# Second cross attention of a Perceiver block: its loop turned from key tiles to query tiles, with the exponentials transposed by DMA

## The chip, the cores and the metric

The program runs on one core of one Trainium2 chip. The metric is the time of one execution on the device in microseconds (us), less is better. Matrix products run on TensorE (PE), element-wise work on VectorE (DVE), ScalarE (ACT) and GpSimd (POOL); every DMA of this program is issued by SyncE, whose queue the profile calls SP or SPq.

## The reference, cut to what matters

The program computes six blocks one after the other (cross attention, self attention, experts, and the same again), each added to `x`. The change concerns the fourth, `L1_xattn`, for 8 samples with 64 queries and 1601 context rows of 192 numbers each:

```python
H, DH = 16, 64
xn = layer_norm(x, g_x, b_x)
cn = layer_norm(context, g_c, b_c)
q = (xn @ Wq).reshape(B, N, H, DH).transpose(0, 2, 1, 3)
k = (cn @ Wk).reshape(B, M, H, DH).transpose(0, 2, 1, 3)
v = (cn @ Wv).reshape(B, M, H, DH).transpose(0, 2, 1, 3)
sim = jnp.einsum('bhid,bhjd->bhij', q, k) * scale
attn = jax.nn.softmax(sim, axis=-1)
out = jnp.einsum('bhij,bhjd->bhid', attn, v)
out = out.transpose(0, 2, 1, 3).reshape(B, N, INNER)
return out @ Wo
```

The kernel folds `Wk` into the queries, so that a sample has 16 x 64 = 1024 folded queries of 192 numbers, which are multiplied with the normalised context itself; the weighted sum is taken over the same context, and `Wv` is applied behind the loop.

## The kernel before, in words

All of this is in `stage_l1_cross`, in three blocks. The first block makes the folded queries (`qAh`, `qAl`, `qSB`, `q5`: float16 high and low parts of both halves of the 192 numbers) and prepares the context of sample 0. The second block is the loop over the 8 samples (`b`). The third takes the sums on.

Each sample's context is 13 tiles (`KT`) of 128 keys, the last with 65 (`TAIL`). `c16` holds a tile row by row as float16 high and low parts (`ch`, `cl`), `ct` the same turned, so that the 192 numbers lie on the partitions. The tiles of the next sample are made beside the loop: DVE `stage0` (mean and variance, L2612, L2614), POOL `root` (L2624, L2626), DVE `stage1` (L2619), ACT (L2968), DVE `stage2` (L2982, L2983), then SP turns the tile with one transposing DMA (L2851). SP also loads the next contexts (`load_context`, L273), in two parts per sample.

In the loop before, one step is a key tile `n` with one half `c` of the 1024 queries. `score` (L2903) puts keys on the partitions and 512 queries on the free axis, in 5 passes of 512 columns. ACT takes the exponential twice, once to float32 and once to float16 (`exp`, L2952 and L2953), DVE makes the low half (`lo_half`, L2997), and `weigh` (L2917, L2919, L2921) multiplies those tiles, which already have the keys on the partitions, with the context: 3 products for each of 8 query groups of 128. The 8 groups add up in four banks (`psO`) over all 13 key tiles.

Since the keys lie on the partitions, a query's largest score can't be read along the free axis. So the kernel makes every sample's scores a second time, approximately, with the queries on the partitions: `side` (L2880), 2 passes of 128 columns for each of 13 x 8 blocks, and DVE reduces them (`take`, L2990). For sample 0 the first block does this (`maxima`, L2709, and `take_maxima`, L2788), for samples 1 to 7 the loop of the sample before. The negative maximum goes into the scores as row 65 of the last pass (`spread_shift`, L2890; `c5`, `q5`).

Each engine has its own instruction list, worked off in order; counting semaphores join them. Nothing reorders the lists, so the order is that of the loops in the code.

## Time and profile before

| what | us |
|---|---|
| runs: median of 3 (lowest to highest) | 1546.14 (1543.6 to 1546.62) |
| the profiled execution, its own time | 1548.14 |
| its span on the core | 1546.1 |
| PE busy | 1385.0 (90%) |
| DVE busy | 1008.9 (65%) |
| ACT busy | 761.4 (49%) |
| POOL busy | 266.1 (17%) |

The span runs from the first to the last instruction of the core. Busy shares are of the whole span, over stages with different limits. Issuing a DMA does not count as busy, so SP has no row here; how long it issues is read from its own timeline.

### The profile page before, as it was taken

What the parts mean: (1) busy time and instruction counts of PE and PEld (TensorE: products, weight loads), DVE (VectorE), ACT (ScalarE), POOL (GpSimd) and SP (SyncE); (2) the same over time, 40 slices, a digit from 0 to 9 for tenths busy, and PEclk for the clock granted to TensorE, in tenths of its full rate; (3) what the DMA queues carried; (4) which work ended last, traced back from release to release, by engine and by line L of the source; (5) the groups of instructions that cost most, each with busy time, mean ns of one, the idle gap of its engine ahead of it and who ended that gap; (6) DMA issues with size and microseconds to landing.
All of it is one profiled execution on the core that took longest, in us unless ns stands there. A gap on an engine that the chain in (4) does not pass through costs nothing. (4 is left out here: it accounts for less than half of the span.)

```text
span 1546.1 us, 40157 instructions
## 1 busy us (share of the span) xinstructions
PE 1385.0 (90%) x16479; PEld 1053.7 (68%) x16479; DVE 1008.9 (65%) x2345; ACT 761.4 (49%) x1417; POOL 266.1 (17%) x384
## 2 busy tenths in 40 slices
PE   6999999978967888799999999999998897975798
PEld 4887878845555764477777777777766445765697
DVE  6676766535758738686877778687633246668964
ACT  5676767624426426355555555555453143434521
POOL 3223232203420000021121212112100021110000
PEclk9999999977989999899999999999999899987999
DMA  4113311001036311021212112120004011205400
GB/s 141 50 51 114 96 50 51 7 19 28 22 111 200 116 45 34 1 48 29 50 27 52 42 27 50 30 58 19 17 1 164 5 49 28 89 36 178 150 2 15
DMA packets 93551, 89.03 MB, mean 58 GB/s; under 512 B 47048, under 2 KB 75020, under 8 KB 93372
## 3 DMA queue, kind: packets, MB, share of 16 engines
q1 hardware_dynamic: 93372, 86.48, 19.1%
q8 instruction: 133, 2.18, 0.6%
q14 instruction: 46, 0.38, 0.1%
HBM read 71.86 MB, written 0.52 MB: 47 GB/s over the span
## 5 line engine op out<-in xcount | busy, mean ns | idle before, releaser
L2952 ACT ACTIVATE y<-l1x_psS_loop 128x512 f32<-128x512 f32 (+1 forms) x208 | 124.1, 597 | 215.2 <-PE l1x_psS_loop L2903 211.0
L2917 PE MATMUL l1x_psO_loop<-l1x_c,l1x_eh 128*128 128x193 f16 (+1 forms) x832 | 206.3, 248 | 0.0
L2921 PE MATMUL l1x_psO_loop<-l1x_c,l1x_el 128*128 128x193 f16 (+1 forms) x832 | 206.2, 248 | 0.0
L2919 PE MATMUL l1x_psO_loop<-l1x_c,l1x_eh 128*128 128x192 f16 (+1 forms) x832 | 205.6, 247 | 0.0
L2997 DVE TENSOR_TENSOR l1x_el<-y,l1x_eh 128x512 f16<-128x512 f32 (+1 forms) x208 | 141.5, 683 | 67.6 <-ACT l1x_eh L2953 65.7
L2990 DVE TENSOR_REDUCE l1x_tops<-l1x_psM_loop 128x4 f32<-128x512 f32 (+1 forms) x182 | 120.6, 669 | 53.8 <-PE l1x_psM_loop L2880 53.1
L2903 PE MATMUL l1x_psS_loop<-l1x_qAh,region 128*128 128x512 f16 (+1 forms) x416 | 124.9, 382 | 3.5 <-ACT l1x_eh L2953 2.2
L2953 ACT ACTIVATE l1x_eh<-l1x_psS_loop 128x512 f16<-128x512 f32 (+1 forms) x208 | 123.0, 591 | 0.0
L714 ACT ACTIVATE l0x_e<-l0x_psS,l0x_rn 128x1024 f32<-128x1024 f32 x104 | 110.6, 1110 | 11.8 <-PE l0x_psS L577 9.5
L2624 POOL TENSOR_SCALAR l1x_rstd<-l1x_aggr 128x1 f32<-128x1 f32 x91 | 29.9, 329 | 406.2 <-DVE l1x_aggr L2614 405.8
L2880 PE MATMUL l1x_psM_loop<-region,l1x_qAh 128*128 128x128 f16 (+1 forms) x728 | 98.4, 217 | 0.0
L2880 PE MATMUL l1x_psM_loop<-region,l1x_qSB 128*128 128x128 f16 (+1 forms) x728 | 98.2, 217 | 0.0
L2919 PEld LDWEIGHTS l1x_psO_loop<-l1x_c,l1x_eh 128*128 128x128 f16 (+1 forms) x832 | 82.3, 99 | 8.2
L2917 PEld LDWEIGHTS l1x_psO_loop<-l1x_c,l1x_eh 128*128 128x128 f16 (+1 forms) x832 | 82.0, 99 | 7.9
L489 POOL TENSOR_TENSOR l0x_rn<-l0x_kss,minus_half 128x2 f32<-128x2 f32 x52 | 45.7, 879 | 211.9 <-DVE l0x_kss L771 211.9
L2921 PEld LDWEIGHTS l1x_psO_loop<-l1x_c,l1x_el 128*128 128x128 f16 (+1 forms) x832 | 81.4, 98 | 0.0
L702 ACT ACTIVATE l0x_ksq<-l0x_psP 128x256 f32<-128x256 f32 x104 | 39.8, 382 | 83.6 <-PE l0x_psP L550 82.6
L2903 PE MATMUL l1x_psS_loop<-l1x_q,region 65*128 65x512 f16 (+1 forms) x208 | 79.5, 382 | 0.0
L2903 PE MATMUL l1x_psS_loop<-l1x_qAl,region 128*128 128x512 f16 (+1 forms) x208 | 79.2, 381 | 0.0
L2903 PE MATMUL l1x_psS_loop<-l1x_qSB,region 128*128 128x512 f16 (+1 forms) x208 | 79.1, 380 | 0.0
L2880 PEld LDWEIGHTS l1x_psM_loop<-region,l1x_qAh 128*128 128x128 f16 x728 | 70.1, 98 | 10.7
L577 PE MATMUL l0x_psS<-l0x_qb,l0x_kh 64*128 64x256 f16 x832 | 77.1, 270 | 0.0
(507 smaller groups left out, 3872.1 us busy)
## 6 DMA issues: line engine op xcount, KB each, us to landing
region<-in_c_l_experts SPq DMA_DIRECT2D x32, 512.0 KB, 4.9
region<-in_c_l_experts SPq DMA_DIRECT2D x36, 384.0 KB, 3.9
region<-in_c_ctx SPq DMA_DIRECT2D x8, 672.0 KB, 4.9
...
```

The source lines that it names most:

```text
L489: pool.tensor_tensor(rn[:, at], kss[:, at], core.minus_half[:, 0:2], ALU.pow).then_inc(rnorms, 1)
L577: ins = pe.matmul(psS[:, g % 2, a, c * HQ * N:(c + 1) * HQ * N], k[part, g % 4, cols], qb[part, g // KT, q, c, :, :].rearrange("p h q -> p ...
L714: act.activation(e32[:, g % 4, :], psS[:, g % 2, :, :].rearrange("p a n -> p (a n)"), ACT.Exp, scale=rn[:, g % 4:g % 4 + 1]).then_inc(expe ...
L2880: ins = pe.matmul(ps[:, g * P:g * P + keys], q[:, j, cols], ct[:, slot, m, x * P:x * P + keys], start=(i == 0), stop=(i == 1))
L2903: ins = pe.matmul(psS[0:keys, c * 512:(c + 1) * 512], x[0:rows, s, n, k:k + keys], q[0:rows, bass.ds(b, 1), c * 512:(c + 1) * 512].rearran ...
L2917: pe.matmul(psO[:, o:o + VW], eh[0:keys, e, cols], ch[0:keys, s, n, ONE:LO], start=first, stop=False, skip_group_check=True)
L2919: pe.matmul(psO[:, o + 1:o + VW], eh[0:keys, e, cols], cl[0:keys, s, n, :], start=False, stop=False, skip_group_check=True)
L2921: ins = pe.matmul(psO[:, o:o + VW], el[0:keys, e, cols], ch[0:keys, s, n, ONE:LO], start=False, stop=(n == KT - 1), skip_group_check=True)
L2952: act.activation(e32[0:keys, c, :], ps, ACT.Exp)
L2953: act.activation(eh[0:keys, e, c * 512:(c + 1) * 512], ps, ACT.Exp).then_inc(exped.sem, 1)
L2990: dve.tensor_reduce(tops[:, 4 * c:4 * c + 4, m], bM.bank(job)[:, :].rearrange("p (g k) -> p g k", k=P)[:, :, 0:keys], AX.X, ALU.max).then_ ...
L2997: dve.tensor_tensor(el[0:keys, e, c * 512:(c + 1) * 512], e32[0:keys, c, :], eh[0:keys, e, c * 512:(c + 1) * 512], ALU.subtract).then_inc( ...
```

## The change

A step `t` is now one group of 128 queries of one sample, against all 1601 keys: 8 x 8 = 64 steps (`STEPS`). The keys are taken in two halves `h`, of 1024 and of 577 columns. The queries lie on the partitions, so that:

- DVE reads the true maximum along the free axis of the scores themselves (`maximum`), takes the larger of the two halves and its negative (`shift`), and ACT gives it to the exponential as bias. The second making of the scores (`maxima`, `side`), its reductions and `spread_shift` go.
- The exponentials have the keys on the free axis and must be turned for `weigh`. SP issues one transposing DMA per half, `turn_exps`: 16 blocks of 128x128 float16 for `h` = 0 (8 key tiles, high and low half), 10 blocks for `h` = 1.
- PE works `weigh(t - 2)` behind `score(t)`; `psS` has six banks in three pairs, `psO` two.
- ACT divides the sums (`out`) in place of DVE. The subtraction and scaling of the next context move from DVE `stage1` to ACT (`norm`), for which POOL makes -mean/deviation with two more small operations per tile.
- The next sample's tiles are made in steps 0 to 6 of the 8 (`coming_tiles`), 3, 3, 2, 3 and 2 of them; their transposing DMAs stand on SP in steps 2 to 6 of a sample.

The core of the diff:

```diff
-    m_jobs = lambda n: [f"m{m}.{c}" for m in tiles(n - 4) for c in range(2)]
-    m_names = [j for n in range(KT) for j in m_jobs(n)] + ["sh0", "sh1"]
+    STEPS = B * G
+    HALF = [range(0, 8), range(8, KT)]
+    KEYS = [8 * P, M - 8 * P]
+    ROOM = [8 * P, (KT - 8) * P]
...
+            pool.tensor_scalar(minus_mean[:, m:m + 1], aggr[:, m, 0:1], -1.0, None, ALU.mult).then_inc(meaned.sem, 1)
...
+            pool.tensor_tensor(minus_mean[:, m:m + 1], minus_mean[:, m:m + 1], rstd[:, m:m + 1], ALU.mult)\
+                .then_inc(biased.sem, 1)
...
-        e32 = core.y[:, :, :].rearrange("p a n -> p (a n)").rearrange("p (c n) -> p c n", c=2)
-        eh, el = lsb("eh", [P, 2, HN], F16), lsb("el", [P, 2, HN], F16)
-        rden = lsb("rden", [P, G])
+        ct = ready.ct
+
+
+        e32 = [core.y[:, :, :].rearrange("p a n -> p (a n)"), lsb("e32", [P, KEYS[1]])]
+        e16_0 = lsb("e16", [P, 2, 2, ROOM[0]], F16)
+
+        e16 = [[e16_0[:, k, :, :] for k in range(2)],
+               [part[:, 0:2 * ROOM[1]].rearrange("p (a n) -> p a n", a=2)
+                for part in (ready.rest, core.yT[:, :, :].rearrange("p c n -> p (c n)").bitcast(F16))]]
+        eT = [ready.spare, lsb("eT", [P, 2 * KT, P], F16)]
...
-                def maxima(m, c):
...
-                    for m in tops_beside(pr):
-                        maxima(m, 0)
-                for m, c in tops_behind:
-                    maxima(m, c)
...
-            psS, psO = bank("psS", 2), bank("psO", 4)
-            one_bank = lambda ps: ps[:, :].rearrange("p (k n) -> p k n", n=512)
-            bM = Bank(one_bank(bank("psM", 2)), sem("M_filled_loop"), sem("M_taken_loop"), m_names, 2)
+            bank = lambda what, n: pctx.enter_context(nc.psum_tensor(f"l1x_{what}_loop", [P, n, 512], F32))
+            psS, psO = bank("psS", 6), bank("psO", 2)
...
+            coming_tiles = lambda t, later: [m for m in range(KT) if m * 5 // KT == t % G - later] if t < STEPS - G else []
+            block_of = lambda m, lo: m + 8 * lo if m < 8 else 16 + m - 8 + (KT - 8) * lo
+            scores_of = lambda u: psS[:, u % 3 * 2:u % 3 * 2 + 2, :].rearrange("p c n -> p (c n)")[:, 0:KEYS[u % 2]]
...
+                def turn_exps(t, h):
+                    first, blocks = 16 * h, ROOM[h] // P * 2
+                    sp.wait_ge(e_split, 2 * t + h + 1)
+                    if t >= 2:
+                        sp.wait_ge(weighed, t - 1)
+                    sp.dma_start(eT[t % 2][:, first:first + blocks, :],
+                                 e16[h][t % 2][:, :, :].rearrange("p a n -> p (a n)"),
+                                 transpose=True).then_inc(e_turned[h][t % 2], 16)
+
+                for t in range(STEPS):
+                    j = t // G + 1
+                    if t:
+                        turn_exps(t - 1, 1)
+                    for m in coming_tiles(t, 2):
+                        turn_tile(j, m)
+                        if j + 1 < B and m in (SPLIT - 1, KT - 1):
+                            load_context(sp, j + 1, 0 if m < KT - 1 else 1)
+                    turn_exps(t, 0)
+                turn_exps(STEPS - 1, 1)
...
-                def side(job, b, j, slot, turn):
-
-                    m, c = [int(v) for v in job[1:].split(".")]
-                    ps, keys = bM.bank(job), P if m < KT - 1 else TAIL
-                    turned_tile(pe, turn * KT + m)
-                    pe.wait_ge(bM.taken, bM.free(job, turn))
-                    for g in range(4):
...
+                def score(t, h):
+                    u, b, cols = 2 * t + h, t // G, slice(t % G * P, (t % G + 1) * P)
+                    if b and t % G == 0:
+                        for m in (HALF[h][-2], HALF[h][-1]):
+                            turned_tile(pe, (b - 1) * KT + m)
+                    if u >= 3:
+                        pe.wait_ge(exped, u - 2)
+                    passes = ((qAh, 0, P), (qAh, 2 * P, P), (qAl, 0, P), (qSB, P, P), (q5, P, DH))
+                    for i, (q, x, rows) in enumerate(passes):
+                        for c in range(2):
+                            ms = HALF[h][4 * c:4 * c + 4]
+                            keys = P if ms[-1] < KT - 1 else TAIL
+                            ins = pe.matmul(psS[:, u % 3 * 2 + c, 0:len(ms) * keys].rearrange("p (n k) -> p n k", k=keys),
+                                            q[0:rows, b, cols], ct[0:rows, b % 2, ms[0]:ms[-1] + 1, x:x + keys],
+                                            start=(i == 0), stop=(i == len(passes) - 1))
+                    ins.then_inc(scored, 1)
+
+                def weigh(t):
+                    s, ps = t // G % 2, psO[:, t % 2, :]
+                    if t >= 2:
+                        pe.wait_ge(out_taken, t - 1)
+                    for h in range(2):
+                        pe.wait_ge(e_turned[h][t % 2], 16 * (t // 2 + 1))
+                        for m in HALF[h]:
+                            keys = P if m < KT - 1 else TAIL
+                            hi, lo = [eT[t % 2][0:keys, block_of(m, k), :] for k in range(2)]
+                            pe.matmul(ps[:, 0:VW], hi, ch[0:keys, s, m, ONE:LO], start=(m == 0), stop=False,
+                                      skip_group_check=True)
+                            pe.matmul(ps[:, 1:VW], hi, cl[0:keys, s, m, :], start=False, stop=False, skip_group_check=True)
+                            ins = pe.matmul(ps[:, 0:VW], lo, ch[0:keys, s, m, ONE:LO], start=False, stop=(m == KT - 1),
+                                            skip_group_check=True)
+                    ins.then_inc(weighed, 1)
+
+                for t in range(STEPS + 2):
+                    if t < STEPS:
+                        score(t, 0)
+                        score(t, 1)
+                    if t >= 2:
+                        weigh(t - 2)
...
+                def out(t):
+                    act.wait_ge(rdenned, t + 1)
+                    b, g, scale = t // G, t % G, rden[:, t % 2:t % 2 + 1]
+                    act.activation(aA[:, b, g, :], psO[:, t % 2, 1:1 + P], ACT.Copy, scale=scale)
+                    act.activation(aB[:, b, g, :], psO[:, t % 2, 1 + P:VW], ACT.Copy, scale=scale).then_inc(out_taken, 1)
+
+                def norm(m, j):
+                    slot = j % 2
+
+                    if j >= 2:
+                        act.wait_ge(weighed, (j - 1) * G)
+                    act.wait_ge(biased.sem, biased.at(j - 1, m))
+                    values = dict(scale=rstd[:, m:m + 1], bias=minus_mean[:, m:m + 1])
+                    act.activation(ch[:, slot, m, HI:LO], raw[:, m, :], ACT.Identity, **values)
+                    act.activation(raw[:, m, :], raw[:, m, :], ACT.Identity, **values).then_inc(c_hi.sem, 1)
+
+                def exp(t, h):
+                    if h == 0:
+                        act.wait_ge(shifted, t + 1)
+                    if t:
+                        act.wait_ge(e_split, 2 * t + h - 1)
+                    if t >= 2:
+                        act.wait_ge(e_turned[h][t % 2], 16 * (t // 2))
+                    ps, bias = scores_of(2 * t + h), minus_top[:, t % 2:t % 2 + 1]
+                    act.activation(e32[h][:, 0:KEYS[h]], ps, ACT.Exp, bias=bias)
+                    act.activation(e16[h][t % 2][:, 0, 0:KEYS[h]], ps, ACT.Exp, bias=bias).then_inc(exped, 1)
+
+                for t in range(STEPS + 3):
+                    if t >= 3:
+                        out(t - 3)
+                    for m in coming_tiles(t, 2):
+                        norm(m, t // G + 1)
+                    for h in range(2 if t < STEPS else 0):
+                        exp(t, h)
...
+                def maximum(t, h):
+                    dve.wait_ge(scored, 2 * t + h + 1)
+                    dve.tensor_reduce(tops[:, t % 2, h:h + 1], scores_of(2 * t + h), AX.X, ALU.max).then_inc(topped, 1)
...
+                def shift(t):
+                    dve.wait_ge(topped, 2 * t + 2)
+                    dve.scalar_tensor_tensor(minus_top[:, t % 2:t % 2 + 1], tops[:, t % 2, 0:1], tops[:, t % 2, 1:2],
+                                             minus_one[:, :], ALU.max, ALU.mult).then_inc(shifted, 1)
+
+                def lo_half(t, h):
+                    dve.wait_ge(exped, 2 * t + h + 1)
+                    dve.tensor_tensor(e16[h][t % 2][:, 1, 0:KEYS[h]], e32[h][:, 0:KEYS[h]], e16[h][t % 2][:, 0, 0:KEYS[h]],
+                                      ALU.subtract).then_inc(e_split, 1)
...
+                for t in range(STEPS + 3):
+                    if t >= 3:
+                        denominators(t - 3)
+                    if t < STEPS:
+                        maximum(t, 0)
+                    if 1 <= t <= STEPS:
+                        lo_half(t - 1, 1)
+                    if t < STEPS:
+                        maximum(t, 1)
+                        shift(t)
+                        for m in coming_tiles(t, 0):
+                            stage0(dve, m, t // G + 1)
+                        for m in coming_tiles(t, 2):
+                            stage2(m, t // G + 1)
+                        lo_half(t, 0)
...
```

What stands on SP for the loop, in order (`region`, `l1x_eT` are the two halves of the turned exponentials; `l1x_c` is `c16`, a context tile). Before, from the start of the loop:

```order
L2851 DMA_TRANSPOSE region<-l1x_c 128x3x128 x7
L273 DMA region<-in_c_ctx 128x7x192
L2851 DMA_TRANSPOSE region<-l1x_c 128x3x128 x6
L273 DMA region<-in_c_ctx 128x6x192
L2851 DMA_TRANSPOSE region<-l1x_c 128x3x128 x7
```

After, from the start of the loop, steps 0 to 4:

```order
L2822 DMA_TRANSPOSE region<-l1x_e 128x16x128
L2822 DMA_TRANSPOSE region<-region 128x10x128
L2822 DMA_TRANSPOSE l1x_eT<-l1x_e 128x16x128
L2822 DMA_TRANSPOSE l1x_eT<-yT 128x10x128
L2814 DMA_TRANSPOSE region<-l1x_c 128x3x128 x3
L2822 DMA_TRANSPOSE region<-l1x_e 128x16x128
L2822 DMA_TRANSPOSE region<-region 128x10x128
L2814 DMA_TRANSPOSE region<-l1x_c 128x3x128 x3
L2822 DMA_TRANSPOSE l1x_eT<-l1x_e 128x16x128
L2822 DMA_TRANSPOSE l1x_eT<-yT 128x10x128
L2814 DMA_TRANSPOSE region<-l1x_c 128x3x128
L275 DMA region<-in_c_ctx 128x7x192
```

SP issued 13 transposes of 3 blocks for a sample; now 16 more stand between them, of 16 and of 10 blocks.

On PE, in the middle of sample 0, before (`l1x_psM_loop` is the bank of the maxima, `psS` of the scores, `psO` of the sums):

```order
L2903 MATMUL l1x_psS_loop<-l1x_qAh,region 128x512 x2
L2903 MATMUL l1x_psS_loop<-l1x_qAl,region 128x512
L2903 MATMUL l1x_psS_loop<-l1x_qSB,region 128x512
L2903 MATMUL l1x_psS_loop<-l1x_q,region 128x512
L2880 MATMUL l1x_psM_loop<-region,l1x_qAh 128x128
L2880 MATMUL l1x_psM_loop<-region,l1x_qSB 128x128
L2880 MATMUL l1x_psM_loop<-region,l1x_qAh 128x128
```

After, the second half of a step's scores and the first products of the sum two steps behind it:

```order
L2857 MATMUL l1x_psS_loop<-region,l1x_qAl 128x512
L2857 MATMUL l1x_psS_loop<-region,l1x_qAl 128x65
L2857 MATMUL l1x_psS_loop<-region,l1x_qSB 128x512
L2857 MATMUL l1x_psS_loop<-region,l1x_qSB 128x65
L2857 MATMUL l1x_psS_loop<-region,l1x_q 128x512
L2857 MATMUL l1x_psS_loop<-region,l1x_q 128x65
L2871 MATMUL l1x_psO_loop<-l1x_c,region 128x193
L2873 MATMUL l1x_psO_loop<-l1x_c,region 128x192
```

The products into `psM` are gone, the tile of 65 keys now costs 65 columns in place of 512, and `weigh` reads what a DMA has turned.

## Rows read from the trace of the kernel before

**Rows 1.** Busy us by stage: first block, sample 0, samples 1 to 6, sample 7.
```profile
core 0: us, PE busy (x) PEld busy (x) DVE busy (x) ACT busy (x) POOL busy (x), PEclk, DMA share, GB/s
580.00:651.64 71.64, 57.89 (x351) 31.53 (x351) 56.57 (x129) 35.21 (x81) 3.39 (x4) 0.90 0.07 18
651.64:720.66 69.02, 67.97 (x659) 50.96 (x660) 48.40 (x120) 36.81 (x81) 12.64 (x26) 0.98 0.16 39
720.66:1119.72 399.06, 397.88 (x3949) 302.54 (x3950) 300.66 (x733) 214.50 (x480) 78.62 (x156) 1.00 0.16 37
1119.72:1176.90 57.18, 54.63 (x442) 38.72 (x442) 22.04 (x32) 28.17 (x52) 0.00 (x0) 1.00 0.00 1
```

**Rows 2.** The longest wait of the loop: who waited for whom, total, times, longest.
```profile
ACT y L2952 <- PE l1x_psS_loop L2903: 211.0, 125, 3.4
```

**Rows 3.** Timeline, PE in the loop: start us, us, line.
```profile
735.17 0.25 PE L2917 MATMUL l1x_psO_loop<-l1x_c,l1x_eh 128*128 128x193 f16 x1
735.25 0.25 PE L2919 MATMUL l1x_psO_loop<-l1x_c,l1x_eh 128*128 128x192 f16 x1
...
736.55 0.38 PE L2903 MATMUL l1x_psS_loop<-l1x_qAl,region 128*128 128x512 f16 x1
...
736.77 0.38 PE L2903 MATMUL l1x_psS_loop<-l1x_qSB,region 128*128 128x512 f16 x1
```

**Rows 4.** Transposing DMAs of the loop (L2851): issue time in ns, time to landing.
```profile
L2851 SPq DMA_TRANSPOSE region<-l1x_c x91: 1178/1182/1940, 661.4 to 1101.9; - x91
...
DMA to landing us min/median/max: 2.3/2.3/6.2
```

**Rows 5.** Timeline of SP: a lone transpose, and two kinds of plain DMA.
```profile
534.96 0.38 SPq L278 DMA_DIRECT2D region<-in_L_xattn_Wq  x1
...
702.81 1.18 SPq L2851 DMA_TRANSPOSE region<-l1x_c  x1
704.04 0.57 SPq L273 DMA_DIRECT2D region<-in_c_ctx  x1
```

**Rows 6.** Short windows, columns as in rows 1: the plain DMAs' first data.
```profile
705.25:705.30 0.05, 0.05 (x2) 0.00 (x0) 0.05 (x1) 0.05 (x2) 0.00 (x0) 1.00 1.09 15
...
535.95:536.00 0.05, 0.05 (x5) 0.05 (x2) 0.00 (x0) 0.00 (x0) 0.00 (x0) 1.00 2.34 164
```

**Rows 7.** Windows of 0.1 us: the data of the transpose issued at 702.81.
```profile
703.90:704.00 0.10, 0.10 (x5) 0.10 (x3) 0.00 (x0) 0.00 (x0) 0.00 (x0) 1.00 0.07 15
...
704.20:704.30 0.10, 0.10 (x5) 0.10 (x3) 0.00 (x0) 0.10 (x1) 0.00 (x0) 1.00 1.10 225
...
704.50:704.60 0.10, 0.10 (x2) 0.05 (x1) 0.10 (x1) 0.10 (x2) 0.00 (x0) 1.00 0.15 33
```

**Rows 8.** Groups of the loop by form: count, busy us, mean ns, idle before.
```profile
L2997 DVE TENSOR_TENSOR l1x_el<-y,l1x_eh 128x512 f16<-128x512 f32 x192 | 130.5, 682 | 56.8 <-ACT l1x_eh L2953 54.8
...
L2952 ACT ACTIVATE y<-l1x_psS_loop 128x512 f32<-128x512 f32 x192 | 114.6, 597 | 197.0 <-PE l1x_psS_loop L2903 193.1 <-DVE l1x_el L2997 2.2
L2990 DVE TENSOR_REDUCE l1x_tops<-l1x_psM_loop 128x4 f32<-128x512 f32 x168 | 114.5, 689 | 45.0 <-PE l1x_psM_loop L2880 44.2
...
L2968 ACT ACTIVATE l1x_c<-region 128x192 f16<-128x192 f32 x91 | 31.0, 363 | 7.6 <-DVE region L2619 7.6
...
L2990 DVE TENSOR_REDUCE l1x_tops<-l1x_psM_loop 128x4 f32<-128x260 f32 x14 | 6.0, 430 | 8.9 <-PE l1x_psM_loop L2880 8.9
```

**Rows 9.** Timeline of DVE, first block: low halves of the queries and maxima.
```profile
610.03 0.75 DVE L2810 SCALAR_TENSOR_TENSOR l1x_qAl<-l1x_psF_first,l1x_gscale,l1x_qAh 128x512 f16<-128x512 f32 x1 [0.49 <-ACT l1x_qAh L2766]
...
613.39 0.75 DVE L2810 SCALAR_TENSOR_TENSOR l1x_qAl<-l1x_psF_first,l1x_gscale,l1x_qAh 128x512 f16<-128x512 f32 x1 [0.64 <-ACT l1x_qAh L2766]
...
649.62 0.18 DVE L2823 TENSOR_SCALAR l1x_shift<-l1x_top 128x8 f16<-128x8 f32 x1
```

**Rows 10.** Windows, columns as in rows 1: TensorE's clock behind idle time.
```profile
620.00:624.00 4.00, 1.78 (x23) 1.31 (x22) 3.70 (x7) 2.30 (x7) 0.00 (x0) 1.00 0.00 0
624.00:628.00 4.00, 4.00 (x26) 2.16 (x23) 1.82 (x4) 2.21 (x4) 0.00 (x0) 0.57 0.00 0
```

248 lines of the change are left out of this document (31 added, 217 removed).

## The prediction

> **What bounds the kernel now.** I read the busy times by stage first. The loop lasts from 651.64 to 1176.90, 525.3 us of the span. PE is busy in 397.9 of the 399.1 us of samples 1 to 6, at a granted clock of 1.00: 66.5 us a sample [rows 1]. The last sample, which makes no maxima for a next one, takes 57.2 with 2.1 us behind its last product. DVE is at 75% and ACT at 54%. The waits say the same: ACT waits 211 us for PE's scores, PE for nobody [rows 2]. So the loop is bound by PE's columns, and it runs them near its best pace: the products of `weigh` start 0.083 us apart, passes of 512 columns 0.215 us apart [rows 3]. The first block is another matter: there DVE makes the low halves of the queries and the maxima of sample 0 one behind the other, and PE is busy 58 of 72 us [rows 1, 9].
>
> Then I read SP, which no busy share shows. It issues a transpose of 3 blocks in 1.18 us (91 times, median 1182 ns) [rows 4], a plain DMA in 0.38 to 0.57 us [rows 5]. Before, that is 13 x 1.18 = 15.4 us of 66.5. It will be the question here.
>
> **The first block** loses `maxima` and its reductions. Rounds of four low halves start at 610.03 and 613.39, 3.4 us apart, as long as no maxima stand between; I take 3.5. The rounds that start at 613.39 and three more then end at 613.4 + 3 x 3.5 + 2.7 = 626.6, where DVE's last operation now ends at 649.8 [rows 9]. That is 23 us, and ACT's copies of the shifts behind it another 1: **-24 us**. The bounds are -17 (the 26 reductions alone, 0.69 each less some overlap) and -26.
>
> **PE in the loop.** A step has 5 x 1601 = 8005 columns of scores at 0.215/512 us, 3.36 us, and 39 products of `weigh` at 0.083, 3.24 us: 6.6 us a step, 53 us a sample, in place of 66.5. If PE stayed the bound the 8 samples would take 424 us.
>
> **DVE, ACT and POOL in the loop.** A reduction of 512 columns takes 0.689 us, one of 260 takes 0.430, so a column costs 1.03 ns and the start 0.16 [rows 8]. Halves of 1024 and 577 columns: 1.21 and 0.75 us, about the same for `lo_half` (0.682 for 512). With two small operations that is 4.4 us a step, and the next context adds at most 1.8: of DVE's 300.7/6 = 50.1 us a sample [rows 1] the 26 reductions and 26 low halves take 35.4 [rows 8], the rest, 14.7, is spread over 8 steps (`stage1` goes from it). That makes 6.2 of PE's 6.6 us. ACT: 0.597 us for 512 and 0.363 for 192 give 0.73 ns a column [rows 8], so four exponentials take 3.2 us, `norm` 1.2, `out` 0.5: 4.9 us. POOL, busy 78.6 of 399 us [rows 1], about doubles its work. None of these is past PE's 6.6, DVE nearly. In the steps with three tiles DVE has 4.4 + 3 x 14.7/13 = 7.8 us, but neighbouring steps without tiles have 4.4, and scores have three pairs of banks. I charge nothing for it, up to 1 us a sample if it isn't hidden.
>
> **SP in the loop.** Each step adds a transpose of 16 blocks and one of 10. The trace has only transposes of 3 blocks, so 1.18 us must be split into a part per instruction, F, and a part per block, p = (1.18 - F)/3. A step then costs 2F + 26p = 2.36 + 20p.
>
> - Plain DMAs move their first data 0.64 and 0.61 us after their issue ends (704.61 to 705.25; 535.34 to 535.95) [rows 5, 6]. The transpose issued at 702.81 moves its first at 703.95, before its issue ends at 703.99 [rows 5, 7]. With the same lag its first block was handed over at 703.35: F = 0.54, p = 0.21.
> - Its data flow for 0.45 to 0.6 us, at 225 GB/s in the middle [rows 7]; 32 KB at that rate is 0.148 us. If the flow follows the hand-over, p is 0.148 to 0.2.
>
> I take **p = 0.18**, F = 0.64, between the two readings. A step costs SP 3.52 + 2.44 = 5.96 us. A sample: 8 x 5.96 = 47.7, 13 context tiles 15.4, two context loads 1.1, and 31 gaps of 0.07 (from 703.99 to 704.04 a gap is 0.05 [rows 5], some have two waits) 2.2: **66.4 us**, over PE's 53. SP becomes the bound. In steps 2 to 6 it needs up to 9.5 us; a step's turned exponentials have about 4.5 us to spare, which two such steps use up, and steps of 5.96 + 0.14 against 6.6 give back 0.5 each. So SP issues almost without a pause. Queued behind its waiting transpose are all context tiles and loads, and PE waits for the landing. That the rest of the ring keeps up I read from its order: between two issues of the same half SP needs at least 12 us, while scores, maximum, two exponentials and `lo_half` need about 10.
>
> Sum of the loop: until the first exponentials can be turned 10.5 us (an estimate: scores 5 from a standing start, maximum and shift 1.3, exponentials 2.1 or a little more, low half 1.2), 7 x 66.4 = 465, the last sample 50 (PE needs 53, but is 4.5 behind and catches up), landing, half a `weigh`, `out` and the end of the block 4: **529.5 us, against 525.3: +4**.
>
> Span: 1546.1 - 24 + 4 = 1526. The profiled execution's own time is 2.0 above its span, 1548.1, and the median of the runs, 1546.1, is 2.0 below that. So the median to expect is about **1527 us**. Bounds of p alone: 0.148 gives 61.3 a sample and 1493 us, 0.21 gives 71.2 and 1562. The point from which the change costs is p = 0.197: 64 x (2.36 + 20p) must stay under 403. That is close, and I say so.
>
> The Trainium skill, "DMA: Bandwidth & Descriptors", in "Latency and other measured facts", has 261 GB/s for transposing DMAs on one kernel. The 225 GB/s of rows 7 is near it. By that rule alone, 26 blocks of 32 KB are 3.3 us a step, hidden behind PE; this is the first rival.
>
> **Rivals.**
>
> - *The issue price hardly depends on the size* (F near 1.18). SP then needs 2.4 us a step and 5.9 with three tiles, PE stays the bound: 424 + 4 of drain, 4 of start and end, 432 us in the loop: 1546 - 24 - 93 = **1429**, to 1475 if some heavy steps stick out. For it: the data flow in one burst at full rate, as if prepared [rows 7]. Against it: 1.18 us is twice a plain issue, and the data start before it ends.
> - *The block costs SP more than 0.197 us*, **slower**. With F = 0.54 the time is 1562, and with F as small as the smallest plain issue here, 0.38, p is 0.267, a step 7.7, a sample 80 and the loop 9.5 + 560 + 62.8 + 4 = 636: 1633. I take **1575** for this case. For it: the lag of the first data [rows 5, 6, 7]. Against it: the flow is over 0.6 us after it began, no longer.
> - *TensorE's clock falls in the gaps.* After 4 us with 1.8 us of PE work the next 4 us ran at 0.57, near 1.2 GHz [rows 10]. PE would idle some 3 us in each of 35 heavy steps; 2 us more for each, if not hidden in SP's time, is 70 us: about 1590. SP's surplus covers it, so little speaks for it.
>
> The Trainium skill's same page, in the table on instruction cost in "Why a DMA increments its semaphore by 16 and not by 1", counts for earlier generations 631 cycles for a small transpose and 32 per tile (262,144 for 8,192) of the sequencer. If a tile is 16 rows of 128, 3 blocks are 24 tiles, 1399 cycles for the 1.18 us of rows 4, and a step's 26 blocks 6.7 us: an estimate of 1570, inside the second rival, whose chance it raises somewhat.
>
> **Chances.** Forecast (p 0.148 to 0.197, 1493 to 1546) 0.42; issue without a price per block 0.18; block price above 0.197 0.35; clock 0.05. Range: from 1435, which leaves out the lowest part of the first rival, to 1610, which leaves out the dearest part of the second. About 0.2% (3 us) is what a measurement here can tell from no change. Faster: 0.18 and 0.38 of the forecast, 0.56; within 0.2% 0.04; slower 0.40.
>
> **What would show it.** In the changed kernel's trace the SP queue has the two issue times directly: 3.5 us for 16 blocks and 2.4 for 10 bear me out, 1.2 for both is the first rival, over 3.8 and 2.6 the second. The loop should last 530 us, with PE busy near 80%, and PE's wait for the transposes as its longest; steps with context tiles should take 9 to 9.5 us, the others about 6.6. The first block should end 24 us sooner. I am wrong if PE waits for scores' banks or maxima rather than DMAs, or if data land long after their issue, so that not the issuing but the moving is the bound.

## The result, and the profile after

The changed kernel takes 1495.64 us (median of 4 runs, 1492.35 to 1500.06), the kernel before 1546.38 in the same job. The ratio is 0.9672 [0.9637, 0.9706]: 50.7 us faster. I had forecast 1527.

Where the time came from, in the two profiled executions (spans 1546.1 and 1495.3):

| stretch | before | after | difference |
|---|---|---|---|
| up to the stage's first operation (DVE) | 580.60 | 579.07 | -1.5 |
| first block | to 651.64, 71.0 | to 623.60, 44.5 | -26.5 |
| loop | to 1176.90, 525.3 | to 1123.97, 500.4 | -24.9 |
| all behind it | 369.2 | 371.3 | +2.1 |

These are the windows that answer to [rows 1]: first block, most of samples 1 to 7, and six undisturbed steps near the end (columns: us, busy of each engine, granted clock, DMA share, GB/s).

```profile
579.07:623.60 44.53, 41.52 (x135) 18.05 (x135) 37.27 (x100) 32.27 (x66) 3.65 (x4) 0.97 0.11 29
651.00:1065.00 414.00, 387.83 (x3145) 257.62 (x3143) 288.21 (x659) 287.14 (x494) 135.97 (x331) 0.98 0.81 150
1064.40:1107.80 43.40, 43.40 (x360) 28.50 (x358) 24.52 (x38) 23.80 (x37) 0.00 (x0) 1.00 0.69 122
```

In the quiet stretch (the third row) PE is busy without a gap, in the long one (the second) 26 of 414 us are gaps. The DMA engines, at a share of 0.16 before, stand at 0.81. SP's issues, which I had made the bound, are short. The transposes of exponentials by issue time (ns, shortest, median, longest), 16 blocks in the first and third row and 10 in the others, then their landing:

```profile
L2822 SPq DMA_TRANSPOSE region<-l1x_e x32: 1442/1964/4164, 632.1 to 1107.9; - x32
L2822 SPq DMA_TRANSPOSE region<-region x32: 1253/1357/2717, 634.0 to 1110.6; - x32
L2822 SPq DMA_TRANSPOSE l1x_eT<-l1x_e x32: 1496/1996/4011, 638.2 to 1115.0; - x32
L2822 SPq DMA_TRANSPOSE l1x_eT<-yT x32: 1252/1654/2562, 640.7 to 1117.0; - x32
...
DMA to landing us min/median/max: 3.3/4.4/7.3
```

Where [rows 4] had 1.18 us for 3 blocks, 16 now take 1.44 at the least: 0.26 us for 13 blocks more, 0.02 each. I had 3.52 us. The longer ones are issues that something held up. A stretch of SP's timeline shows what stands around them (start, issue time; x3 are three context transposes):

```profile
732.07 3.93 SPq L2814 DMA_TRANSPOSE region<-l1x_c  x3
736.09 1.82 SPq L2822 DMA_TRANSPOSE l1x_eT<-l1x_e  x1
738.00 1.90 SPq L2822 DMA_TRANSPOSE l1x_eT<-yT  x1
739.99 3.35 SPq L2814 DMA_TRANSPOSE region<-l1x_c  x2
743.39 0.57 SPq L275 DMA_DIRECT2D region<-in_c_ctx  x1
744.06 3.82 SPq L2822 DMA_TRANSPOSE region<-l1x_e  x1
```

The 16-block transpose at 744.06 stands behind a context load in SP's queue and is issued for 3.82 us. Who waits for it, in ACT's and PE's timelines, and TensorE's clock around it:

```profile
750.05 1.11 ACT L2911 ACTIVATE y<-l1x_psS_loop,l1x_minus_top 128x1024 f32<-128x1024 f32 x1 [5.01 <-DMA region<-l1x_e]
750.08 0.32 PE L2871 MATMUL l1x_psO_loop<-l1x_c,region 128*128 128x193 f16 x1 [2.40 <-DMA region<-l1x_e]
...
746.00:748.00 2.00, 1.69 (x12) 0.60 (x10) 1.72 (x2) 0.00 (x0) 0.00 (x0) 1.00 1.10 303
748.00:750.00 2.00, 0.00 (x0) 0.00 (x0) 1.76 (x6) 0.00 (x0) 0.11 (x1) 0.79 1.22 266
750.00:752.00 2.00, 1.92 (x13) 1.81 (x14) 0.61 (x3) 1.95 (x2) 1.53 (x6) 0.50 1.08 202
752.00:754.00 2.00, 2.00 (x15) 1.87 (x13) 1.23 (x1) 1.44 (x3) 1.60 (x5) 0.50 1.14 215
```

PE waits 2.40 us for the landing, and the next 5 to 6 us run at a granted 0.50, that is 1.2 GHz. A simple measure of a step is the distance of two reciprocals, as DVE's timeline has them:

```profile
737.20 0.16 DVE L2949 RECIPROCAL l1x_rden<-l1x_psO_loop 128x1 f32<-128x1 f32 x1
744.27 0.16 DVE L2949 RECIPROCAL l1x_rden<-l1x_psO_loop 128x1 f32<-128x1 f32 x1
756.38 0.17 DVE L2949 RECIPROCAL l1x_rden<-l1x_psO_loop 128x1 f32<-128x1 f32 x1 [2.95 <-PE l1x_psO_loop L2874]
...
1086.54 0.16 DVE L2949 RECIPROCAL l1x_rden<-l1x_psO_loop 128x1 f32<-128x1 f32 x1
1093.62 0.16 DVE L2949 RECIPROCAL l1x_rden<-l1x_psO_loop 128x1 f32<-128x1 f32 x1
```

A step is 7.07 or 7.08 us where nothing is late, and 12.11 here. By this measure samples 1 to 6 take 63.9, 61.8, 62.5, 60.8, 64.7 and 57.8 us, and 8 x 7.08 would be 56.6. Sample 6 is the last that prepares context tiles, and the first without a context load beside them. So there are two things to explain: why an undisturbed step is 7.08 and not 6.6, and what the stalls are. The longest waits (who waits for whom, total, times, longest) say that DMAs now come into the chain, though DVE's maxima are the longer wait of an idle ACT:

```profile
ACT y L2911 <- DVE l1x_minus_top L2930: 101.8, 56, 4.3
...
ACT y L2911 <- DMA region<-l1x_e: 25.0, 6, 5.3
```

### The profile page after: what moved, and what is told of

Same layout as the page of the kernel before. It is cut to its first block and busy times, and to the rows that moved or that the text cites. A ratio compares the mean times of both kernels' runs of the same rounds, so it can differ in the third digit from the quotient of the medians.

```text
span 1495.3 us, 37357 instructions
## 1 busy us (share of the span) xinstructions
PE 1313.0 (88%) x14991; PEld 954.6 (64%) x14991; DVE 955.5 (64%) x2183; ACT 813.7 (54%) x1356; POOL 325.1 (22%) x566
## 5 line engine op out<-in xcount | busy, mean ns | idle before, releaser
L2926 DVE TENSOR_REDUCE l1x_tops<-l1x_psS_loop 128x1 f32<-128x1024 f32 (+1 forms) x128 | 126.4, 988 | 64.8 <-PE l1x_psS_loop L2857 63.9
L2911 ACT ACTIVATE y<-l1x_psS_loop,l1x_minus_top 128x1024 f32<-128x1024 f32 x64 | 71.3, 1114 | 134.8 <-DVE l1x_minus_top L2930 101.8
L2871 PE MATMUL l1x_psO_loop<-l1x_c,region 128*128 128x193 f16 (+1 forms) x416 | 108.3, 260 | 17.4 <-DMA region<-l1x_e 15.2
L2935 DVE TENSOR_TENSOR l1x_e<-y,l1x_e 128x1024 f16<-128x1024 f32 x64 | 78.3, 1223 | 62.5 <-ACT l1x_e L2912 62.5
L2871 PE MATMUL l1x_psO_loop<-l1x_c,l1x_eT 128*128 128x193 f16 (+1 forms) x416 | 104.3, 251 | 11.4 <-DMA l1x_eT<-l1x_e 11.4
L2857 PE MATMUL l1x_psS_loop<-region,l1x_qAh 128*128 128x512 f16 (+1 forms) x512 | 109.0, 335 | 5.3 <-ACT l1x_e L2912 3.2
L2874 PE MATMUL l1x_psO_loop<-l1x_c,region 128*128 128x193 f16 (+1 forms) x416 | 107.8, 259 | 0.0
L2873 PE MATMUL l1x_psO_loop<-l1x_c,region 128*128 128x192 f16 (+1 forms) x416 | 107.8, 259 | 0.0
L2874 PE MATMUL l1x_psO_loop<-l1x_c,l1x_eT 128*128 128x193 f16 (+1 forms) x416 | 104.0, 250 | 0.0
L2873 PE MATMUL l1x_psO_loop<-l1x_c,l1x_eT 128*128 128x192 f16 (+1 forms) x416 | 103.8, 249 | 0.0
L2912 ACT ACTIVATE l1x_e<-l1x_psS_loop,l1x_minus_top 128x1024 f16<-128x1024 f32 x64 | 70.8, 1107 | 0.0
L2857 PE MATMUL l1x_psS_loop<-region,l1x_q 64*128 64x512 f16 (+1 forms) x256 | 65.4, 336 | 0.0
```

The source lines that it names most:

```text
L2857: ins = pe.matmul(psS[:, u % 3 * 2 + c, 0:len(ms) * keys].rearrange("p (n k) -> p n k", k=keys), q[0:rows, b, cols], ct[0:rows, b % 2, ms[ ...
L2871: pe.matmul(ps[:, 0:VW], hi, ch[0:keys, s, m, ONE:LO], start=(m == 0), stop=False, skip_group_check=True)
L2873: pe.matmul(ps[:, 1:VW], hi, cl[0:keys, s, m, :], start=False, stop=False, skip_group_check=True)
L2874: ins = pe.matmul(ps[:, 0:VW], lo, ch[0:keys, s, m, ONE:LO], start=False, stop=(m == KT - 1), skip_group_check=True)
L2911: act.activation(e32[h][:, 0:KEYS[h]], ps, ACT.Exp, bias=bias)
L2912: act.activation(e16[h][t % 2][:, 0, 0:KEYS[h]], ps, ACT.Exp, bias=bias).then_inc(exped, 1)
```

## The experiments

Each was timed beside the kernel before, whose median was 1547.7 to 1550.6 in these jobs. The last column turns the ratio into us from the changed kernel's 0.9672 [0.9637, 0.9706] at 1496 us. Both ratios have an interval, so differences under some 6 us can't be told from none. one_block, no_ctx and small_load leave out data and give wrong values; they serve for timing alone.

| kernel | median us | ratio [interval] | from the changed kernel |
|---|---|---|---|
| q65 | 1489.84 | 0.9619 [0.9597, 0.9640] | -8 |
| one_block | 1492.38 | 0.9637 [0.9614, 0.9659] | -5 |
| split_e | 1500.26 | 0.9695 [0.9674, 0.9716] | +4 |
| no_ctx | 1470.23 | 0.9493 [0.9466, 0.9520] | -28 |
| small_load | 1482.70 | 0.9571 [0.9548, 0.9594] | -16 |
| late_load | 1488.62 | 0.9614 [0.9589, 0.9639] | -9 |
| sems4 | 1495.73 | 0.9647 [0.9623, 0.9670] | -4 |
| spread6 | 1507.14 | 0.9732 [0.9711, 0.9754] | +9 |
| act_load | 1485.28 | 0.9585 [0.9566, 0.9604] | -13 |
| tiles_last | 1503.35 | 0.9702 [0.9682, 0.9721] | +5 |
| best8 | 1484.59 | 0.9574 [0.9539, 0.9610] | -15 |
| best9 | 1480.80 | 0.9559 [0.9540, 0.9578] | -17 |
| free_load | 1489.98 | 0.9619 [0.9600, 0.9639] | -8 |
| best11 | 1482.52 | 0.9565 [0.9544, 0.9586] | -17 |
| best12 | 1495.38 | 0.9655 [0.9627, 0.9682] | -3 |
| best13 | 1477.70 | 0.9538 [0.9516, 0.9559] | -21 |
| best14 | 1470.83 | 0.9488 [0.9467, 0.9510] | -28 |

### The pace of a step: q65

The fifth pass of the scores has 64 rows of weights now; before it had 65, the last for the shift. q65 gives it a 65th row of zeros (lines cut to what changes).

```diff
-        q5 = lsb("q5", [DH, B, HN], F16)
+        q5 = lsb("q5", [DH + 1, B, HN], F16)
+                dve.memset(q5[DH:DH + 1, :, :], 0.0)
-(qSB, P, P), (q5, P, DH))
+(qSB, P, P), (q5, P, DH + 1))
```

> The changed kernel, but the last pass of the scores (q5) has 65 rows of weights, the 65th zero, in place of 64. In the trace of the changed kernel a step without context tiles takes 7.08 us with PE never idle, where the prediction had 6.6; the weight loads of 64 rows start only when the product before them has ended. Theory W (a weight load of 64 rows among loads of 128 cannot hide): those steps fall to 6.6 us; 8 of them in the last sample and about 3 in each of 7 others, so 29 x 0.45 = 13 us less, about 1483 us. Rival (the columns themselves are slower, or the loads are hidden and the gap has another cause): steps stay at 7.08 and the time at 1495. Rival (SP sets even those steps): only the last sample gains, 1491.

PE's timeline, first of the changed kernel, then of this one (x2 are two products of 512 columns):

```profile
1085.88 0.59 PE L2857 MATMUL l1x_psS_loop<-region,l1x_qAl 128*128 128x512 f16 x2
1086.31 0.59 PE L2857 MATMUL l1x_psS_loop<-region,l1x_qSB 128*128 128x512 f16 x2
1086.84 0.60 PE L2857 MATMUL l1x_psS_loop<-region,l1x_q 64*128 64x512 f16 x2
1087.37 0.67 PE L2857 MATMUL l1x_psS_loop<-region,l1x_qAh 128*128 128x512 f16 x4
...
1086.83 0.11 PEld L2857 LDWEIGHTS l1x_psS_loop<-region,l1x_q 64*128 64x128 f16 x2 [0.42 <-issue]
```

```profile
1087.35 0.59 PE L2858 MATMUL l1x_psS_loop<-region,l1x_qAl 128*128 128x512 f16 x2
1087.78 0.60 PE L2858 MATMUL l1x_psS_loop<-region,l1x_qSB 128*128 128x512 f16 x2
1088.21 0.60 PE L2858 MATMUL l1x_psS_loop<-region,l1x_q 65*128 65x512 f16 x2
1088.65 0.66 PE L2858 MATMUL l1x_psS_loop<-region,l1x_qAh 128*128 128x512 f16 x4
...
1088.00 0.32 PEld L2858 LDWEIGHTS l1x_psS_loop<-region,l1x_q 65*128 65x128 f16 x2
```

With 128 and 65 rows a pair starts every 0.43 us. Into the 64-row weights and out of them it is 0.53: 0.10 us more at each of four changes a step. The load of the 65 rows (PEld) starts at 1088.00, 0.21 us ahead of its first product at 1088.21; that of the 64 rows only at 1086.83, with its product at 1086.84. The undisturbed step fell from 7.08 to 6.67 us, close to my 6.6. The time fell by 8 us only, not by the 13 that I expected and of some 26 that 64 steps would give: the samples still take 61.8, 60.8, 61.7, 61.5 and 62.3 us. What TensorE gains goes to the stalls.

### Instructions or bytes: one_block, split_e

From the third sample on, the context transposes bring 1 block of 3 (one_block; the other blocks keep what they held). In split_e the 16-block transposes are two of 8 blocks.

```diff
+                    wide = 3 * P if j == 1 else P
-                    sp.dma_start(ct[...] , c16[:, j % 2, m, HI:HI + 3 * P],
+                    sp.dma_start(ct[... 0:wide ...], c16[:, j % 2, m, HI:HI + wide],
```

> The changed kernel, but from the third sample on a context tile's transpose turns only 1 of its 3 blocks (the rest of the turned context is stale). As many instructions on SP, 156 blocks less data. Theory S (a transpose costs SP about 1.1 us to start whatever its size, and in steps with context tiles SP's row of issues is the limit): each of these 78 issues stays near 1.15 us, steps with context tiles stay at 7.9 to 8.4, and the time falls by at most 10 us, to 1485. Rival D (the moving of the data is the limit there): 2 blocks less at 0.16 us for each of 78 tiles, 25 us less, 1470.

```diff
+                    parts = 2 - h
+                    n = blocks // parts
+                    for k in range(parts):
+                        sp.dma_start(eT[t % 2][:, first + k * n:first + (k + 1) * n, :], ...
```

> The changed kernel, but the 16 blocks of h = 0 are turned by two instructions of 8. The same data, 64 more instructions on SP. Theory S: 1.1 us more in each of the 35 steps with context tiles, partly hidden where the first instruction is held up by data anyway, nothing in the others: 20 to 38 us more, 1515 to 1533. Rival D (moving the data is the limit): no change, 1495.

Neither moves the time beyond the intervals: one_block comes out as theory S has it, split_e as rival D, so neither theory holds as it was put. Together they measure an issue that nothing holds up, by its size (shortest of each row; the first is of one_block, which has both sizes in it, the second of split_e):

```profile
L2815 SPq DMA_TRANSPOSE region<-l1x_c x91: 1093/1187/2232, 645.8 to 1051.4; - x91
```

```profile
L2826 SPq DMA_TRANSPOSE region<-l1x_e x64: 1231/1324/2750, 631.3 to 1108.4; - x64
```

1 block 1.09 us, 3 blocks 1.18 [rows 4], 8 blocks 1.23, 10 blocks 1.25, 16 blocks 1.44. So the price is some 1.07 us for the instruction and 0.02 for a block. Two issues of 8 blocks in place of one of 16 are about 1 us more of SP's time in each of 64 steps, and cost the kernel 4 us, within the intervals: over the whole loop SP's time is not the bound. The steps with context tiles are another matter, and the next runs go into them.

### What the stalls need: no_ctx, small_load, act_load

no_ctx leaves out the context transposes from the third sample on, and with them TensorE's waits for them at a sample's start; loads and SP's waits for `stage2` stay.

```diff
                     for m in coming_tiles(t, 2):
-                        turn_tile(j, m)
+                        if j == 1:
+                            turn_tile(j, m)
+                        else:
+                            sp.wait_ge(c_lo.sem, c_lo.at(j, m))
```

> The changed kernel without the transposes of the context tiles from the third sample on (the turned context of the first two is used again); SP only waits for the tiles' semaphores. Theories S and D both: the 30 steps that lose them fall from a mean of 7.9 to 8.4 us to PE's 7.08, about 5.5 us in each of 6 samples, 33 us less, 1462. Rival (DVE with its 7.8 us of work in those steps, or ACT, is the limit there): little change, over 1485.

Behind sample 0, which keeps its transposes, all stalls are gone: samples 1 to 6 take 56.6 or 56.7 us each, and the DVE rows that answer to those above are evenly spaced.

```profile
737.13 0.16 DVE L2952 RECIPROCAL l1x_rden<-l1x_psO_loop 128x1 f32<-128x1 f32 x1
744.21 0.16 DVE L2952 RECIPROCAL l1x_rden<-l1x_psO_loop 128x1 f32<-128x1 f32 x1
751.29 0.16 DVE L2952 RECIPROCAL l1x_rden<-l1x_psO_loop 128x1 f32<-128x1 f32 x1
```

So neither DVE's 7.8 us in steps with three tiles nor ACT sets anything, and the stalls are worth some 28 us. The loads are still there, though, and hold nobody. The next two take the load's part, not the transposes'.

```diff
-                            load_context(sp, j + 1, part)
+                                n = SPLIT * part
+                                sp.dma_start(raw[:, n:n + 1, :], ...[:, n:n + 1, :]).then_inc(raw_loaded[part], 16)
```

> From the fourth sample on, the two loads of the next context bring only the first of their 7 and 6 tiles; the other tiles keep the numbers they had. The loads' issues, the transposes and their waits stay. Theory L (the transposes of exponentials queue behind the load that SP issues just ahead of one of them: 7 tiles of 128x256 32-bit numbers are 0.92 MB, some 3 to 4 us at the 205 to 300 GB/s that the windows show): the 4 to 8 us of stall in each sample go from the fourth sample on, every step is 7.08 us, and the time is 15 to 22 us below the changed kernel's 1496, about 1477. Theory I (the issues of the three context transposes of a step, with the waits for the transposes two before, fill SP's step: 2 x 1.3 + 3 x 1.3 us and what waits): at most 4 us are gained, 1492 to 1498. Without context transposes, but with these loads, no step was over 7.08 us: that says the load alone does not stall, so if L holds it does only beside I, and both remedies would work.

```diff
-                        if j + 1 < B and m in (SPLIT - 1, KT - 1):
-                            load_context(sp, j + 1, 0 if m < KT - 1 else 1)
...
+                    for m in coming_tiles(t, 2):            # ScalarE, behind its exponentials
+                        if t // G + 2 < B and m in (SPLIT - 1, KT - 1):
+                            act.wait_ge(c_lo.sem, c_lo.at(t // G + 1, m))
+                            load_context(act, t // G + 2, 0 if m < KT - 1 else 1)
```

> The two context loads of a sample are issued by ScalarE's queue (behind its exponentials of the same step) in place of SP's. Bytes and loads are whole. Theory O (order in SP's queue: the transposes of exponentials stand behind a load in the same queue and can't pass it): the 12 us steps go as they did with the small loads, where the time was 14 to 16 us below the changed kernel: 1480 to 1486. Theory E (the 16 DMA engines are shared, and the bytes of a load take their time whichever queue brings them): the long steps stay, 1493 to 1500. ScalarE pays 2 x 0.57 us a sample for the issues, which its idle time covers.

small_load gives 16 us, act_load 13 with every byte still moved. (Theory L was worked out with 0.92 MB and 3 to 4 us for a load; the profile's own list of DMA issues has 672 and 576 KB, which is 1.9 to 3.4 us at 202 to 303 GB/s.) These differences hold the noise of all six blocks: in the traces of no_ctx and small_load the stages behind the loop take 5 us longer than in the other three. The loop alone, from the table load of its first exponential to its last `out`, took in the traces, one of each:

| | changed | one_block | act_load | small_load | no_ctx |
|---|---|---|---|---|---|
| loop, us | 500.0 | 497.5 | 490.1 | 479.5 | 469.4 |

So of 31 us of stalls some 20 go with the load's data, and about half of these go by its place alone. With act_load steps of 9.65 to 10.18 us remain, in other places than before, and PE waits 16.5 us in 10 waits for the exponentials; with small_load no step of samples 1 to 6 is over 8.4 us. TensorE's clock has a part in this. In small_load the window of the changed kernel's second row above is:

```profile
651.00:1065.00 414.00, 398.98 (x3322) 263.76 (x3320) 299.64 (x680) 296.67 (x507) 136.83 (x332) 1.00 0.79 144
```

The granted clock is 1.00 where it was 0.98, which over 414 us is some 8 us of full-speed work (an estimate).

Neither the load nor the context tiles stall the loop alone. With the load and no tiles (no_ctx) a sample takes 56.6 us. With tiles and no load, in sample 6 of the changed kernel, it takes 57.8. Together they take 61 to 65.

What the tiles add is hardly their bytes. one_block leaves out two thirds of these, and its loop is 2.5 us shorter; no_ctx leaves out the rest and the instructions, and is another 28 us shorter. SP's timelines suggest why. In the changed kernel SP needs from 732.07 to 739.99, 7.92 us, for three context transposes and the two of the exponentials, and a step is 7.08. In one_block it needs 7.80:

```profile
734.32 3.82 SPq L2815 DMA_TRANSPOSE region<-l1x_c  x3
738.23 1.83 SPq L2823 DMA_TRANSPOSE l1x_eT<-l1x_e  x1
740.16 1.87 SPq L2823 DMA_TRANSPOSE l1x_eT<-yT  x1
742.12 2.58 SPq L2815 DMA_TRANSPOSE region<-l1x_c  x2
```

While SP issues the three, the DMA engines run nearly empty, at a share of 0.26 in the changed kernel, and the exponentials wait for their turn:

```profile
734.00:736.00 2.00, 2.00 (x24) 1.87 (x23) 0.68 (x4) 2.00 (x3) 0.00 (x0) 1.00 0.26 54
```

So in a sample's three steps with three tiles SP's row of issues is longer than the step, by the number of its instructions and hardly by their blocks. PE takes the exponentials up two steps later, and this slack hides most of it, as sample 6 shows. The load uses it up: the transpose behind it is issued for 3.82 us, in small_load at the same place (743.23) for 2.02. That these two add up to the stalls is my reading of the rows and not shown: split_e makes SP's row in such a step 0.4 us longer (730.87 to 739.19), and its loop, 500.4 us, is not.

A sum of bytes does not do it alone. At 202 to 215 GB/s, the windows at 750 and 752 above, 26 blocks (0.85 MB) take 4.1 us, three context tiles 1.4, a load about 2.7: 8.2 us against a step of 7.08, and 6.8 without the tiles. But with one block in each tile it is 7.3, and one_block should have lost most of its stalls.

The Trainium skill, "DMA: Bandwidth & Descriptors", in "Issuing engines are not separate DMA queues", says that starting DMAs on several engines saves only the sequencer's time for starting them. Here SP is spared 2 x 0.57 us of issue in each of six samples, 6.8 us, and the loop is 10 us shorter, the time 13 with an interval of some 6 either way; no run here shows clearly that more than the issue was saved. The same page, in "Queues, rings and completion order", gives SP and ACT a row of rings of their own on the same 16 engines; the steps of 9.65 to 10.18 us that remain agree with the shared engines.

### Other places and orders: late_load, sems4, spread6, tiles_last, free_load

late_load issues the loads on SP two steps later (t % 8 = 6 and 0), behind the first half's transpose.

```diff
                     turn_exps(t, 0)
+                    for part, at in enumerate((6, 8)):
+                        if 0 <= t - at and (t - at) % G == 0 and (t - at) // G + 2 < B:
+                            load_context(sp, (t - at) // G + 2, part)
```

> The same loads, whole, issued later and behind a transpose of exponentials: the first part behind the first half's transpose of the step in which the last context tiles are turned, the second behind that of the sample's last step but none (two steps later). Theory L: each load then has a whole half step to pass before the next transpose of exponentials, so most of the stalls at steps 4 and 6 go: 1480 to 1486. Theory I: the context transposes still fill SP in the steps that they did: 1492 to 1500, and the raw tiles arrive later, which could hold up the next sample's first tiles (then over 1500).

9 us faster, between the two theories. The steps weighed at 4 and 5 are down to 7.08 in most samples, those at 6 and 7 still go up to 10.9: the load is now ahead of a second half.

sems4: four semaphores, so SP waits for the transpose four before, not two.

```diff
-                    turned_tile(sp, nth - 2)
+                    turned_tile(sp, nth - 4)
```

> Four semaphores for the context transposes in place of two, so that SP waits for the one four before instead of two before it issues the next. Theory W (that pair wait holds SP: a transpose lands 2.3 us after its issue and longer behind queued blocks, so three of them in a row take 4.1 us in place of 3 x 1.2): the x3 issues take 3.5 us, the transposes of exponentials behind them leave earlier, and 8 to 18 us of the 27 us of stalls go: 1478 to 1488. Theory R (a full ring holds SP, or the data queue behind each other, whatever SP waits for): nothing changes, 1494 to 1499.

4 us, within the intervals. Theory W's gain of 8 to 18 did not come, and three context transposes in a row still take SP 3.90 us (from 734.45): the pair wait is not what holds SP.

spread6: 13 tiles over six steps.

```diff
-coming_tiles = ... if m * 5 // KT == t % G - later]
+coming_tiles = ... if m * 6 // KT == t % G - later]
```

> The 13 context tiles of a sample over six steps (3, 2, 2, 2, 2, 2) in place of five (3, 3, 2, 3, 2). The number of issues and bytes is the same. Theory I (SP's time in a step of three tiles decides): two tiles fit (2.6 + 2.6 us in 7.08), three do not quite, so four of the sample's stalls shrink: 1480 to 1488. Theory L (the load ahead): the loads keep their place ahead of a transpose of exponentials, the last one moves one step later, and the time stays within 4 us of 1496; a risk is that the sample's last tiles are then turned only a step ahead of the first product that needs them, which would show as a wait of TensorE for context tiles at the sample's start.

9 us slower, by the risk that was named. The last tiles are issued until 750.0 us, and PE idles ahead of the new sample's first scores; the profile calls this releaser "issue", but its view of the context transposes has PE waiting for them 21.8 us in 6 waits.

```profile
751.21 1.12 PE L2857 MATMUL l1x_psS_loop<-region,l1x_qAh 128*128 128x512 f16 x4 [3.86 <-issue]
```

tiles_last: `turn_exps(t, 0)` stands ahead of the loop over `coming_tiles(t, 2)` in SP's program.

> SP issues the transpose of a step's first half of exponentials ahead of the context transposes and loads of that step, not behind them; the number of instructions is the same. Theory P (place: three context transposes, 4.1 us, in front of the first half's exponentials make them late, the second half has more time): 8 to 15 us below the changed kernel, 1483 to 1490, with the load now ahead of the second half. Theory T (SP's total of a step decides): the stall only moves to the second half, 1494 to 1502.

5 us slower, within the intervals, and not the 8 to 15 faster of theory P: the place alone gains nothing, as theory T has it.

free_load: as late_load, with `(7, 8)` in place of `(6, 8)`, the steps just behind the last context tiles.

> The two whole loads of a context are issued by SP in the two steps after the sample's last context transposes, each behind the transpose of that step's first half. Theory Y (bytes of one step: exponentials 4.1 us, three tiles 1.4 us, a load 3 us): with the loads in steps that have no context tiles, no step has over 7.1 us of data, and the steps of 10 to 12 us go: 1480 to 1486. Theory O (only that a load is ahead of a transpose in the same queue): the second half's transpose now stands behind the load, as in the kernel with late loads, and steps of 9 to 11 us stay, one or two a sample: 1487 to 1492.

The steps of 8 us and over at 4 and 5 became rare, as Y has it, but one step of 11.5 to 13.3 us stands in each of samples 0 to 5, and the time is in theory O's range, for another reason than O's. It is a new wait. DVE needs the next context's raw tiles first thing in the new sample:

```profile
752.14 0.36 DVE L2616 BATCH_NORM_STATS2 l1x_stats<-region 128x6 f32<-128x192 f32 x1 [4.88 <-DMA region<-in_c_ctx]
```

and its maxima are queued behind that. In sum 31.5 us of such waits, 6 times. A load beside context tiles is in the way; one behind them is too late.

### Combinations: best8, best9, best11 to best14

All have the 65 rows. best8: act_load's loads.

> The 65 rows of the small weights and the loads on ScalarE's queue together. If the two add, 7 and 14 us off the changed kernel's 1498: about 1477. If the shorter step of 6.67 us leaves SP too little time (2.6 us for exponentials and 4.1 us for three context transposes are 6.7 us), the step of 6.67 us is kept in the 3 steps without context transposes only, and the time is 1484 to 1490.

best9: these, tiles last, four semaphores.

> As the kernel before it, with the context transposes behind the first half's exponentials and four semaphores for them. If SP's place and pair waits matter beside the loads, 1466 to 1474; if the loads were the whole of it, as the kernel before it, within 3 us.

best11: free_load's loads, four semaphores; best12: the same with tiles last.

> The loads of the kernel before it, with 65 rows of the small weights and four semaphores for the context transposes. If the gains add (7 for the rows, 12 to 16 for the loads, 3 for the semaphores): 1472 to 1478. If a step of 6.67 us brings the stalls back, as with the loads on ScalarE's queue: 1480 to 1486.

> As the kernel before it, with the context transposes behind the first half's exponentials. Ahead or behind: with the loads out of these steps the order of tiles and exponentials should matter less; if the first half is what TensorE waits for, 3 to 6 us below the kernel before it; if the second is, 3 to 6 us above.

best13: loads on ScalarE's queue at (6, 8), tiles last, four semaphores; best14: the same, tiles first.

> Loads on ScalarE's queue, the first part in the last step with context tiles and the second in the next sample's first step; 65 rows of small weights, four semaphores, context transposes behind the first half's exponentials. If the loads' bytes beside context transposes and their lateness are all that is left: under 1475, samples of 56 to 57 us. If only the place changes and the stalls stay: 1478 to 1484, as with the loads on ScalarE's queue in the earlier steps.

> As the kernel before it, with the context transposes ahead of the first half's exponentials. With the loads late, that order was 13 us better (1482.5 against 1495.4): if this holds here too, below the kernel before it by 3 to 13 us; if it came from the load in SP's queue alone, within 3 us.

In best8 the two gains of 8 and 13 us give 15 together, the expectation's second case: what the shorter step gains goes in part to the stalls. best9 brought less than its order and semaphores were to bring, best11 its second case, and best13 lies between its two. best11 against best12 and best14 against best13 say that context tiles belong ahead of the first half's exponentials (13 and 7 us); best9 against best8, which differ in the semaphores too, doesn't (2 us by the ratios the other way, within the intervals). best14 is the best of all, **1470.83 us**, 0.9488 of the kernel before and 28 us under the changed kernel. DVE no longer waits for raw tiles, samples take 57.0 to 58.8 us, and the window of the changed kernel's second row above now holds 3351 products, 7% more than its 3145 (the second line is PE's longest wait for a DMA):

```profile
651.00:1065.00 414.00, 390.32 (x3351) 283.47 (x3350) 301.38 (x677) 297.32 (x512) 136.25 (x330) 0.98 0.85 158
...
PE l1x_psO_loop L2870 <- DMA l1x_eT<-l1x_e: 19.6, 13, 2.9
```

53.4 us a sample, 8 x 6.67, is still 4 to 5 us away, and PE's wait for exponentials is what is left. Steps of 8.30 or 8.40 us recur in all these kernels (7.08 + 1.32, 6.67 + 1.63); why, I can't say from these runs.

## Why the prediction was wrong

The direction was right and the time lay in the range, but a gain of 19 us was forecast where 50.7 came, and the mechanism, SP's issues as the bound of every step, did not hold. That the time fell in the range says little: the range took in most of the first rival.

- **First block, -24:** it was -26.5. Rounds of low halves start 3.0 to 3.3 us apart (607.73, 610.81, 614.11, 617.43, 620.46) where I took 3.5, and I left out that `c5` goes, with its memset of 2.83 us at 589.44 before; little of that shows, as the first low half starts 18.0 us behind the block's first operation, before 18.8.
- **SP's price per block, p = 0.18: the step that failed.** It is about 0.02, with F near 1.07. I read p from where the first data of one transpose appear, and by comparison with plain DMAs, whose lag need not be a transpose's. A transpose's data start 1.1 us after its issue starts; nothing in the trace said that the hand-over is gradual. The other reading, the data in one burst at full rate as if prepared [rows 7], was the first rival's, and the price bears it out. Of 66.4 us a sample, SP's two issues for 8 steps are 2.7 x 8 = 21.6 instead of 47.7.
- **First rival (price hardly depends on size), 0.18:** its mechanism is what happened, and PE bounds every step that nothing disturbs. Its number, 1429 to 1475, is 20 us or more too low, for two reasons that my own terms left out:
- **PE's step, 6.6 us:** 7.08. The columns were counted rightly, but [rows 3] are of passes with 65 rows. The 64-row weights cost four times 0.1 us a step; q65 measures 6.67. 64 x 0.41 is 26 us of steps, of which a kernel with stalls gets back 8 (6 in the loop of the traces).
- **Stalls, put at nothing beside SP's own time:** the loop has 30.6 us over no_ctx (500.0 against 469.4). I had said that data landing long after their issue would prove me wrong, and it did: landing 3.3/4.4/7.3 us against 2.3/2.3/6.2 in [rows 4]. I took the load for 0.57 us of SP's time, and did not ask what its data do to the transpose behind it (3.82 us against 2.02). That SP has too much to do in a step with three tiles I did have, but with 9.5 us where the rows show 7.92, and as a debt that the other steps hardly pay back; without tiles SP now issues some 2.7 us in a step of 7.08. Part is TensorE's clock, which the third rival named: the mean of 0.98 over 414 us makes some 8 us (an estimate), not 70.
- **Chain in the ring:** the estimate that the rest keeps up (DVE 6.2, ACT 4.9 us a step) held; no_ctx shows both fit in 7.08. `stage1`'s work and POOL's cost nothing, as charged.
- **Second rival, slower:** fell with p. By the Trainium skill, "DMA: Bandwidth & Descriptors", in "Why a DMA increments its semaphore by 16 and not by 1", which has 262,144 cycles for 8,192 tiles on earlier generations, 16 blocks would take 2.8 us more than 3 blocks (an estimate, with tiles and cycles as in the prediction); measured is 0.26, and the measurement decides. I had raised the rival's chance for it, and that was wrong.

What stays open: how much of a late step is order in the queue and how much bytes. In single traces the load's place is worth 10 us of loop and its data another 10; by the times it is 13 and 2, with intervals wider than the second. act_load's loads also moved to another moment. It is not shown either what in the context transposes, beside their bytes, makes the stalls: their issues are the nearest cause that the rows have, but split_e adds issues and costs nothing clear.
